# Cross-attention and ternary FFN on eight cores: Dca keys laid out and centred another way, the first Y loaded in two parts, and a new order of all engines

## What was changed

The Dca keys are projected with the 64 keys on the partitions: two products of 512 columns, where before 16 products of 64 columns gave them with the features on the partitions and 4 more turned and centred them. The bias is loaded over 64 rows and added by VectorE, which then centres the heads itself. The first Y is loaded in two parts (columns 0 to 127, and the rest), each with its own casts. The low half of Wv is made by VectorE, the second low half of Wq by GpSimd. The order of the calls on every engine, and with it the PSUM banks, is new throughout.

```diff
-            load_y(0)
+            load_first_y(0)
+            load_first_y(1)
             load_x(0)
...
+            load_bkd()
             load_w(wvf, wv, wv_loaded)
```

```diff
             def project_dca_k(k):
                 pe.wait_ge(yd_loaded, 16)
                 pe.wait_ge(wkd_loaded, 16)
-                for c in range(QC):
-                    for i in range(KC):
-                        mm = pe.matmul(S[k][:, c * DK_ROWS:(c + 1) * DK_ROWS], Wkd[:, i, c * P:(c + 1) * P], Yd[:, i, :],
-                                       start=i == 0, stop=i == KC - 1)
-                mm.then_inc(dk_step, 1)
-
-            def centre_dca_k(k):
-                pe.wait_ge(dk_step, DK_BIASED)
-                for c in range(QC):
-                    mm = pe.matmul(S[k][0:DK_ROWS, c * P:(c + 1) * P], DKT[:, c, :], centre[:, :], start=True, stop=True)
+                for c in range(KC):
+                    mm = pe.matmul(S[k][0:DK_ROWS, :], Yd[:, c, :], Wkd[:, c, :], start=c == 0, stop=c == KC - 1)
                 mm.then_inc(dk_step, 1)
```

```diff
             def bias_dca(k):
                 dve.wait_ge(dk_step, DK_DONE)
-                dve.wait_ge(b_copied, 1)
-                src = S[k][:, 0:NG * DK_ROWS].rearrange("p (g n) -> p g n", g=NG)
-                dve.tensor_tensor(DKT[:, :, :], src, bT[:, :, 1:2].to_broadcast([P, QC, DK_ROWS]), ALU.add).then_inc(dk_step, 1)
+                dve.wait_ge(bkd_loaded, 16)
+                dve.tensor_tensor(DK[:, :], S[k][0:DK_ROWS, :], Bkd[:, :], ALU.add).then_inc(dk_step, 1)
+
+            def centre_dca():
+                dve.wait_ge(dk_step, DK_BIASED)
+                then(dve.tensor_reduce(md[:, :], heads(DK[:, :]), X, ALU.add))
+                dve.scalar_tensor_tensor(out=heads(DK[:, :]), in0=spread(md[:, :], HD), scalar=-1.0 / HD, in1=heads(DK[:, :]),
+                                         op0=ALU.mult, op1=ALU.add).then_inc(dk_step, 1)
```

GpSimd's order at the start:

```diff
             x_norm(0)
-            low_w(Wv, wvf, slice(0, KC), wv_high, 1, v_ready)
+            low_w(Wq, wqf, slice(2, 4), wq_high, 2, q_ready2)
             low_y(1)
             rsqrt_dca()
             x_norm(1)
+            x_norm(2)
             k_norm(1, 0)
-            x_norm(2)
+            k_norm(1, 1)
+            low_y(2)
             low_w(Wo, wof, slice(0, 2), wo_high, 1, o_ready)
             low_w(Wo, wof, slice(2, 4), wo_high, 1, o_ready)
-            k_norm(1, 1)
-            low_y(2)
             k_norm(1, 2)
             q_norm(1)
+            k_norm(2, 0)
+            x_norm(3)
             low_y(3)
-            x_norm(3)
-            k_norm(2, 0)
+            k_norm(2, 1)
             q_norm(2)
-            k_norm(2, 1)
             k_norm(2, 2)
```

More of the change, by code:

```diff
@@ L211, in build @@
         y_high, y_low, y_loaded = sem("y_high"), sem("y_low"), sem("y_loaded")
+        y0_high, y0_low = sem("y0_high"), sem("y0_low")
+        y0_loaded = [sem(f"y0_loaded{i}") for i in range(2)]
         x_bn, x_mv, x_var, x_rstd, x_normed, xt_done, xt_high, xt_low, xb_ready = (
@@ L525, in spread_bias @@
                 for c in range(QC):
-                    mm = pe.matmul(S[k][:, c * P:(c + 1) * P], bT[:, c, 0:1].to_broadcast([P, P]), centre[:, :], start=True, stop=True)
+                    mm = pe.matmul(S[k][:, c * P:(c + 1) * P], bT[:, c:c + 1].to_broadcast([P, P]), centre[:, :], start=True, stop=True)
                 mm.then_inc(bk_spread, 1)
@@ L597, in project_k @@
                 if c == 0 and b > 0:
-                    pe.wait_ge(y_high, b + 1)
-                    pe.wait_ge(y_low, b + 1)
+                    pe.wait_ge(y_high, b)
+                    pe.wait_ge(y_low, b)
+                if c == 1 and b == 0:
+                    pe.wait_ge(y0_high, 2)
+                    pe.wait_ge(y0_low, 2)
                 project_y(b, c, k, Wk, k_done)
@@ L765, in _ @@
-            scores(0, 1, 0, 3)
+            turn_bias(6)
+            spread_bias(1)
+            warm_up(5, 4)
+            project_k(0, 0, 7)
+            project_k(0, 1, 4)
+            pe.wait_ge(bk_ready, 1)
+            turn_x(0, 1)
+            project_k(0, 2, 3)
+            pe.wait_ge(b_copied, 1)
+            project_dca_k(6)
+            project_q(0, 0)
+            project_v(0, 0, 5)
+            pe.wait_ge(k_biased, 3)
+            project_v(0, 1, 3)
+            pe.wait_ge(xt_low, 1)
@@ new lines, in _ @@
+            project_v(0, 2, 1)
+            turn_k(0, 0, 7)
+            turn_k(0, 1, 4)
+            pe.wait_ge(v_copied, 3)
+            project_k(1, 0, 1)
+            pe.wait_ge(dk_step, 2)
+            project_v(1, 0, 6)
+            turn_k(0, 2, 3)
+            pe.wait_ge(kt_full, 2)
+            project_dca_v(4)
+            project_k(1, 1, 7)
+            pe.wait_ge(k_biased, 4)
+            turn_dca(1)
+            pe.wait_ge(q_biased, 1)
+            turn_q(0, 0)
+            pe.wait_ge(dv_copied, 1)
@@ L766, in _ @@
+            turn_x(1, 4)
+            pe.wait_ge(k_biased, 5)
+            project_k(1, 2, 7)
+            pe.wait_ge(qt_full, 1)
+            pe.wait_ge(dkt_full, 1)
+            scores(0, 0, 0, 0)
+            pe.wait_ge(v_copied, 4)
+            scores(0, 0, 1, 5)
+            pe.wait_ge(xt_low, 2)
+            project_q(1, 4)
+            pe.wait_ge(kt_full, 3)
+            scores(0, 1, 0, 2)
             pe.wait_ge(p_exp, 2)
-            scores(0, 1, 1, 6)
+            scores(0, 1, 1, 0)
             pe.wait_ge(k_biased, 6)
-            turn_k(1, 0, 2)
@@ new lines, in _ @@
+            turn_k(1, 0, 2)
+            turn_p(0, 0, 1, 6)
+            pe.wait_ge(v_copied, 5)
+            scores(0, 2, 0, 3)
+            pe.wait_ge(p_exp, 8)
+            turn_p(0, 0, 2, 0)
+            project_v(1, 2, 1)
+            pe.wait_ge(pt_copied, 2)
+            scores(0, 2, 1, 5)
+            pe.wait_ge(kt_full, 4)
+            project_k(2, 0, 2)
+            pe.wait_ge(pt_copied, 3)
+            turn_p(0, 1, 0, 0)
+            pe.wait_ge(p_exp, 10)
+            scores(0, 3, 0, 3)
@@ new lines, in _ @@
+            pe.wait_ge(p_exp, 12)
+            turn_p(0, 1, 1, 5)
+            pe.wait_ge(v_copied, 6)
+            turn_p(0, 1, 2, 1)
+            pe.wait_ge(xt_low, 3)
+            turn_k(1, 1, 7)
+            pe.wait_ge(pt_copied, 5)
+            scores(0, 3, 1, 5)
+            context(0, 0, 0)
+            pe.wait_ge(k_biased, 7)
+            turn_p(0, 2, 0, 2)
+            pe.wait_ge(pt_copied, 6)
+            project_k(2, 1, 1)
+            pe.wait_ge(p_exp, 14)
+            turn_p(0, 2, 1, 3)
@@ L822, in _ @@
-            pe.wait_ge(pt_copied, 7)
-            turn_k(2, 0, 4)
+            turn_k(1, 2, 7)
+            pe.wait_ge(p_exp, 16)
+            turn_p(0, 3, 0, 6)
+            turn_p(0, 3, 1, 5)
+            pe.wait_ge(k_biased, 8)
+            turn_q(1, 1)
+            context(0, 2, 0)
+            pe.wait_ge(pt_copied, 9)
+            fold_bias(4)
+            pe.wait_ge(q_biased, 3)
+            scores(1, 0, 0, 2)
+            pe.wait_ge(pt_copied, 10)
+            turn_d(0, 6)
+            pe.wait_ge(qt_full, 2)
@@ L824, in _ @@
+            turn_k(2, 0, 1)
+            pe.wait_ge(pt_copied, 11)
+            turn_p(0, 3, 2, 5)
+            pe.wait_ge(kt_full, 6)
+            turn_x(3, 7)
+            pe.wait_ge(d_copied, 1)
+            project_k(2, 2, 6)
+            context(0, 3, 0)
+            pe.wait_ge(p_exp, 18)
+            turn_r(0, 3)
             pe.wait_ge(bo_ready, 1)
[L825 to L828, removed]
+            pe.wait_ge(pt_copied, 12)
@@ new lines, in _ @@
+            scores(1, 1, 1, 3)
+            turn_p(1, 0, 1, 5)
+            pe.wait_ge(ctx_normed, 1)
+            project_q(3, 0)
+            pe.wait_ge(k_biased, 10)
+            pe.wait_ge(pt_copied, 13)
+            scores(1, 2, 0, 6)
+            pe.wait_ge(p_exp, 22)
+            turn_k(2, 1, 1)
+            turn_p(1, 0, 2, 2)
+            pe.wait_ge(p_exp, 24)
+            turn_q(2, 3)
+            pe.wait_ge(pt_copied, 14)
+            project_k(3, 1, 5)
+            turn_p(1, 1, 0, 4)
@@ L868, in _ @@
+            pe.wait_ge(q_biased, 4)
+            pe.wait_ge(kt_full, 8)
+            scores(1, 2, 1, 0)
+            pe.wait_ge(p_exp, 26)
+            scores(1, 3, 0, 6)
+            pe.wait_ge(qt_full, 3)
+            turn_p(1, 1, 1, 3)
+            pe.wait_ge(k_biased, 11)
+            context(1, 0, 5)
             pe.wait_ge(pt_copied, 15)
-            scores(1, 3, 0, 6)
+            turn_p(1, 1, 2, 2)
             pe.wait_ge(pt_copied, 16)
-            project_k(3, 1, 5)
-            pe.wait_ge(p_exp, 26)
@@ new lines, in _ @@
+            scores(2, 1, 1, 6)
+            pe.wait_ge(kt_full, 10)
+            turn_p(1, 3, 1, 1)
+            turn_p(1, 3, 2, 2)
+            pe.wait_ge(v_copied, 9)
+            project_k(3, 2, 0)
+            context(1, 2, 5)
+            pe.wait_ge(pt_copied, 23)
+            turn_r(1, 1)
+            pe.wait_ge(k_biased, 12)
+            turn_d(1, 0)
+            pe.wait_ge(pt_copied, 24)
+            turn_p(2, 0, 0, 2)
```

(387 more changed lines are left out.)

925 lines of the change are left out of this document (288 added, 637 removed).

## The computation

```
x = x + xattn(layernorm(x), ctx)        # x (32, 100, 512), ctx (32, 361, 256)
x = x + ffn(layernorm(x))

def xattn(x, y):                        # 16 heads of 32
    y_dca, y_main = y[:, -16:], y[:, :-16]
    k_dca, v_dca = split(y_dca @ Wkv_dca + bkv_dca)
    k_dca = ln_per_head(k_dca)          # (t - mean) * rsqrt(var + eps) * w + b
    q = ln_per_head(x @ Wq + bq)
    k, v = ln_per_head(y_main @ Wk + bk), y_main @ Wv + bv
    return (attn(q, k, v) + attn(q, k_dca, v_dca)) @ Wo + bo

def bitlinear(x, w):                    # rmsnorm, 8-bit activations, ternary weights
    return act_quant(rmsnorm(x)) @ weight_quant(w).T
def ffn(x):
    return bitlinear(silu(bitlinear(x, w1)) * bitlinear(x, w2), w3)
```

## The kernel as it stood

| | value |
|---|---|
| time, median of 3 runs | 189.23 us (188.97 to 189.34) |
| the profiled execution's time | 188.91 us |
| its span, slowest core | 187.1 us (the cores: 180.0 to 187.1) |
| TensorE busy | 171.7 us (92%) |
| VectorE busy | 163.6 us (87%) |
| ScalarE busy | 154.9 us (83%) |
| GpSimd busy | 75.7 us (40%) |
| DMA | 16.84 MB, mean 90 GB/s |

### One profiled run, no edit

One profiled execution on the slowest core, in us unless ns is written; L12 is line 12 of the kernel. 1 busy time (PEld: TensorE's weight loads), 2 busy tenths in 40 slices (PEclk: granted clock), 3 DMA queues, 4 the chain that ended last, 5 costly groups with the idle time before them and its releaser, 6 DMA issues.

```text
span 187.1 us, 3899 instructions; the slowest of 8 cores (180.0 to 187.1 us)
## 1 busy us (share of the span) xinstructions
PE 171.7 (92%) x1356; PEld 119.4 (64%) x1356; DVE 163.6 (87%) x357; ACT 154.9 (83%) x342; POOL 75.7 (40%) x54
## 2 busy tenths in 40 slices
PE   7697778799995999999999999999999999999990
PEld 7556546456671667776667675777566867666650
DVE  1789899999999769998999899987899999999942
ACT  3255338999994769999999999999999999878880
POOL 7012337799697140974747199003201002011110
PEclk9999999999998599999999999999999999999998
DMA  6899998400303117500000024540000000000033
GB/s 151 228 321 252 338 267 304 173 9 8 80 3 107 55 24 277 159 17 0 2 0 4 4 87 168 213 154 7 0 2 0 4 4 0 0 0 0 0 93 88
DMA packets 8404, 16.84 MB, mean 90 GB/s; under 512 B 2774, under 2 KB 3798, under 8 KB 8384
## 3 DMA queue, kind: packets, MB, share of 16 engines
q1 hardware_dynamic: 8380, 16.58, 29.1%
q10 hardware_dynamic: 4, 0.00, 0.0%
HBM read 15.63 MB, written 0.82 MB: 88 GB/s over the span
## 4 chain that ended last, share of the span: by engine, by line
PE 58%; DVE 14%; ACT 9%; issue 7%; POOL 5%; DMA 3%; ACTq 1%; SPq 0%
PE Z L511 12%; PE Z L690 10%; PE Z L642 7%; PE Z L635 7%; PE Z L580 4%; PE Z L714 4%; PE Z L653 4%; ACT Pb L1249 4%; DMA Yf<-yT 3%; ACT W L1128 3%; POOL kr L407 2%; POOL dr L407 2%; PE Z L704 2%; DVE kvar L1713 2%; PE Z L606 2%
## 5 line engine op out<-in xcount | busy, mean ns | idle before, releaser
L1249 ACT ACTIVATE Pb<-Z,nmax 100x345 f32<-100x345 f32 x64 | 34.8, 558 | 2.9 <-DVE nmax L1731 2.6
L407 POOL TENSOR_TENSOR kr<-kvar,half 128x16 f32<-128x16 f32 (+1 forms) x9 | 29.1, 3236 | 17.3 <-DVE kvar L1715 17.0
L1731 DVE TENSOR_REDUCE nmax<-Z 100x2 f32<-100x690 f32 x32 | 27.6, 864 | 0.0
L642 PEld LDWEIGHTS Z<-ident,Pb 100*128 100x128 f32 (+1 forms) x192 | 19.0, 147 | 7.9 <-issue 3.8
L642 PE MATMUL Z<-ident,Pb 100*128 100x100 f32 (+1 forms) x192 | 23.2, 254 | 0.2
L1263 ACT ACTIVATE PTs<-Z 128x400 f32<-128x400 f32 (+1 forms) x48 | 23.0, 515 | 0.1
L690 PE MATMUL Z<-W,XQT 128*100 128x512 fp8e4 (+1 forms) x96 | 21.7, 361 | 0.1
L635 PE MATMUL Z<-KT,QT 32*100 32x361 f32 x128 | 19.3, 511 | 2.2 <-DVE XNTlow L1673 2.1
L1128 ACT ACTIVATE W<-RAW,wscale 128x1408 int8<-128x1408 f32 x12 | 17.9, 1504 | 0.0
L1120 ACT ACTIVATE W<-RAW 128x1408 fp8e4<-128x1408 f32 x12 | 16.6, 1385 | 0.0
L690 PEld LDWEIGHTS Z<-W,XQT 128*100 128x100 bf16 x96 | 11.2, 124 | 6.2 <-issue 1.5
(11 more groups left out here) (201 smaller groups left out, 458.3 us busy)
## 6 DMA issues: line engine op xcount, KB each, us to landing
RAW<-w1r SPq DMA_DIRECT2D x4, 704.0 KB, 16.0
RAW<-w2r SPq DMA_DIRECT2D x4, 704.0 KB, 4.6
RAW<-w3r SPq DMA_DIRECT2D x4, 704.0 KB, 4.2
Yf<-yT SPq DMA_DIRECT2D x4, 361.0 KB, 7.6
wqf<-wq SPq DMA_DIRECT2D x2, 512.0 KB, 8.5
wof<-wo SPq DMA_DIRECT2D x1, 1024.0 KB, 11.5
XC<-x SPq DMA_DIRECT2D x4, 200.0 KB
out<-OUT SPq DMA_DIRECT2D x4, 200.0 KB
```

Of the source, the lines that this page charges most:

```text
L407: pool.tensor_tensor(dst, src, half[0:rows, 0:n], ALU.pow).then_inc(ready, 1)
L642: mm = pe.transpose(S[k][0:ROWS[c], j * S1:j * S1 + S1], Pb[0:S1, g % 2, j, c * P:c * P + ROWS[c]], ident[0:S1, 0:S1])
L1249: act.activation(Pb[0:S1, g % 2, j, :], S[k][0:S1, 0:MAIN], ACT.Exp, bias=nmax[b % 2][:, h:h + 1], accum_out=rsum[b % 2][:, h:h + 1]).then ...
L1731: dve.tensor_reduce(nmax[b % 2][:, h:h + 2], Z[0:S1, k:k + 2, 0:MAIN], X, ALU.max, negate=True).then_inc(s_max, 1)
```

## Timing with the edit

The kernel now needs 1.8% more time.

The changed kernel takes 192.93 us (median of 5 runs, 190.83 to 204.29) against 189.23 us: a ratio of 1.0181, 95% interval [1.0115, 1.0247], so it is slower by 1.8%. Some executions of any of these kernels, two of these five and four of the six in the last experiment, fall in a state in which one die has a lower clock and the time is near 201 to 204 us; the ratios leave those out, the medians do not.

What follows compares the result with a forecast made beforehand. TensorE was taken to bound the kernel from about 68 us, VectorE's and GpSimd's small-pass order before. 189.2 less 3 (hole), 1 (Dca keys) and 0.5 (Y) gave 184.7 us, 8 in 10 between 181.3 and 189.5.

Steps and rivals of the forecast that it cites:

- I expect the hole to shrink on most cores: TensorE's idle stretch and lower clock behind VectorE's 3.98 us Wo fold at 55.08 us: some 3 of 5.3 us gained.
- Cores without it finish early: Cores without the TensorE hole were said to finish early: core 6 took 180.0 us, core 0 187.1 us.
- What bounds the kernel: From about 68 us TensorE sets the pace; before that, the order of VectorE's and GpSimd's small passes does.
- The way to the other side: Packed folds and new Wv pass on VectorE held behind GpSimd, clock lowered again: 191 us; chance of slower 0.20.
- Two wide products to take about 1.0 us: TensorE's Dca keys: two wide products replace narrow ones (1.97 us) and centring (1.06 us), saving 2.0 us of matmul time.
- At most 1 us: Net gain on the Dca keys: 2.0 us less matmul time against about 1.3 us more on VectorE.
- 0.5 us: Gain from the first Y in two parts: first product starts before 8.79 us, later waits take most back.
- the swap of the low halves of Wv and Wq: Wv's low half trades places with half of Wq's: counted as no gain.

Runs made afterwards that it cites:

- the last experiment: Changed kernel with bvs moved ahead, plus a 128x4 reduction in bvs's old place: four runs took 201.34 to 202.32 us, two 186.94 and 186.02 us.

## Review

### Why the prediction was wrong

The main cause: in the new order one tiny VectorE pass, the addition of two bias vectors of 128x4 (bvs), starts beside a GpSimd subtraction (the low half of Wo) and is held until that is over: 2.33 us in place of 0.15. The row maximum, ScalarE's exponentials and TensorE's turns behind it are late, TensorE waits 1.5 us at 51 to 53 us, and its granted clock then falls towards the lower level on seven of eight cores (0.58 on average in 52 to 60 us on the slowest core). With this one pass moved to a place free of such a GpSimd pass, the kernel took 186.4 us, ratio 0.986 to the kernel before; with a copy of the pass put back into the old place 192.1 us, ratio 1.018, the same as the changed kernel.

- **The step that failed: "I expect the hole to shrink on most cores", 3 us of gain.** The prediction took 3 us off for a hole in TensorE's work, caused by a 3.98 us fold (bv times a part of Wo, on VectorE), that the new order would avoid. That hole did go: the folds take 0.73 us or less. But it was counted as a gain of the order, when the order also dealt holds to other passes: bvs (2.33 us), the centring of Q (1.53 us, where it had been 1.20 on the slowest core and is 0.69 free) and RE, the copy of the inverted softmax sums (2.19 us, against 0.43). The clock's loss on the slowest core grew: the missing share times the length is 6.8 us in 52 to 80 us, where it was 3.4.
- **"Cores without it finish early", that is without the hole: misread.** The fold was held on every core before, the early ones too:

```profile
51.82 2.60 DVE L1766 SCALAR_TENSOR_TENSOR wof<-wof,bvs 128x512 f32<-128x512 f32 x1
50.86 3.20 POOL L407 TENSOR_TENSOR qr<-qvar,half 100x16 f32<-100x16 f32 x1
54.03 1.97 POOL L404 TENSOR_TENSOR Y1low<-Yf,Y1high 128x722 fp32r<-128x722 f32 x1
```

These rows are core 6's, which took 180.0 us. On three cores (5, 6 and 7) the fold took 2.60 to 2.62 us, TensorE waited 0.76 to 0.78 us and its clock stayed at 1.00 in 60 to 68 us; on the five others it took 3.96 to 3.98 us, TensorE waited 2.12 to 2.15 us and the clock was 0.61 to 0.79.

- **What bounds the kernel: right up to 68 us.** The prediction had VectorE's and GpSimd's small passes set the time before 68 us and TensorE after it. Waits of TensorE before 68 us cost twice, once as idle time and once by the clock: on a core that kept clock 1.000, taking the hold away was worth 1.6 us; on the slowest core 5.8 us. After 68 us the new order has one more hole of this kind, 1.72 us before 74.29 us.
- **The way to the other side: right mechanism, wrong passes.** The prediction named passes held behind GpSimd and a second fall of the clock, ending at 191 us, and gave "slower" a chance of 0.20; 192.9 was measured. It named the packed folds and the new low half of Wv. Wv's pass took 1.23 us, and the two packed folds together 1.53 us; the held ones were passes that the prediction had not looked at.
- **"Two wide products to take about 1.0 us" for the Dca keys: mis-sized.** They took 1.90 us, against 1.97 for the narrow ones, which were eight products and not sixteen; only the 1.06 us of the centring left TensorE. The two wide products appear as four matmul records of about half a microsecond each; 1.0 us is what two such records would take.
- **"At most 1 us" for the Dca keys and "0.5 us" for the first Y in two parts: no gain seen.** With all new passes and loads in the order of before, the kernel measured 1.003 of the kernel before, interval 0.999 to 1.007. That is the sum of the two and of the swap of the low halves of Wv and Wq, which was counted as nothing; none was run alone. In the changed kernel the first product started at 7.42 us instead of 8.79, but then TensorE stood 2.00 us for the low half, which VectorE now makes behind the statistics of x.

Why the hold: the Trainium skill's page "SBUF — State Buffer", section "SBUF: two separate sides", says that VectorE and GpSimd share one pair of SBUF ports as an exclusive lock. By it, a VectorE pass needs the pair in a two-port mode or, against a GpSimd pass that reads SBUF, with two SBUF inputs; whoever starts first keeps it for the whole instruction and the other one is blocked. The traces agree for bvs and the centring of Q, which have two SBUF inputs, while row maxima, whose input is in PSUM, ran beside GpSimd's subtractions without any hold (48 started inside one on the sixteen cores of before and after, none took over 0.87 us). RE and XN (the normalised x, held in RE's stead when the two were exchanged) have one large input and go from SBUF to SBUF; that they ran in a two-port mode is not shown. The same page of the Trainium skill says in "Who interferes with whom" that a reduction never contends on this chip; with bvs moved away and a 128x4 reduction put into its old place, that pass took 0.15 us and was not held. The traces agree in the other direction too: the key scaling that began together with GpSimd's low half of Y at 44.34 us kept its 0.69 us, and the GpSimd pass took 2.31 us, against 1.71 for the same shape at 71.69 us.

Beside GpSimd's powers of the variance the traces show both. On the same sixteen cores, 77 of 80 key scalings, which have two SBUF inputs, that started while such a power ran kept their plain time (about 0.68 us), against the Trainium skill's rule, and three took about 1.0. But the long fold of before, also with two SBUF inputs, started beside a power and was held by it: on core 6 it began at 51.82 us, would have been done at 52.55 in its plain 0.73 us, and ended at 54.42, just behind the power's end at 54.06. On the slowest core it was still not done when the power ended at 56.82 us, 1.7 us after the fold's start, and then stood behind the subtraction of Y as well. Why a power holds the fold and lets a key scaling pass is not shown.

What stays open: how much the second hold (RE, or XN in its place) and that of the centring of Q are worth, and why the clock falls on some cores and not on others after the same held pass.

### What to carry to other kernels

A short VectorE pass whose operands all lie in SBUF can cost as much as the GpSimd subtraction it happens to start beside. When an order is made, list GpSimd's long two-input passes and keep such VectorE passes, however small, away from them, or put passes that read PSUM or reduce there. Where TensorE then waits even 1.5 us, look at the granted clock of the next 10 to 20 us on every core: the slowest core's time is set there, and a long pass that vanished from its old place should be looked for elsewhere before it is counted as a gain.

### What the runs showed that was not expected

- One pass of 0.15 us in another place moves an eight-core kernel of 190 us by about 6 us, more than the whole change did (3.7 us by the medians, 3.4 by the ratio).
- After the same 2.33 us hold on every core, the mean granted clock of the cores ranged from 0.964 to 1.000 in one run, and their spans from 184.1 to 190.5 us.
- One-input passes were held too: in the changed kernel a multiplication and addition of constants over 128x16 took 2.30 us instead of 0.17 on six of eight cores, beside the low half of Wq that GpSimd now makes at 14 us.
- The hold follows what comes next: with RE and XN exchanged, XN took 1.93 us instead of 0.53 and RE 0.43 instead of 2.19.
- Two f32 products of 512 columns with a 128x64 stationary operand (1.90 us) were hardly faster than eight of 64 columns with a 128x128 one (1.97 us).
